# Folding the experts' weights on TensorE instead of GpSimd, with three small loads moved to the end of the loading order

## The chip, the cores and the metric

The kernel runs on the eight cores of one Trainium2 chip. Each core works on 4 of the 32 images and holds its own copy of all weights. The metric is the device time, in microseconds (us), of the slowest core. Engines are named as in the profile: PE is TensorE (PEld its weight loads), DVE is VectorE, ACT is ScalarE, POOL is GpSimd, SP is SyncE, which here only issues DMA transfers.

## The reference

For x of shape (32, 64, 64, 128), cut to what matters:

```
x = x + conv(layernorm(x))           # linear attention, 4 heads of 32, per image
  qkv = x @ w_qkv ; q = softmax over a head's 32 / sqrt(32) ; k = softmax over all 4096 tokens
  out = (q . (k^T v / n)) @ w_out + b_out
  out = (out - mean) * rsqrt(var + eps) * ln_scale
t = x as tokens
t = t + ffn(layernorm(t))            # 8 experts, the 2 with the largest router probability
  p = softmax(t @ router_w + router_b) ; expert_out = t @ expert_w[e] + expert_b[e]
  sum over the two of p_k / (p_1 + p_2) * expert_out
```

All inputs are float32. The last of the 128 rows of the experts' and the router's weights is handled apart: the kernel subtracts it from all other rows and puts the biases in its place. The normalised token sums to zero over its 128 channels, so channel 127 equals minus the sum of the others; a constant row can stand in its place and carry the biases.

## The kernel before, in words

**Tiling and slots.** A core's 16384 tokens are 32 macro tiles m of 512 tokens (4 tiles t of 128), 8 macro tiles to an image. The program is a software pipeline over slots n: in slot n a step named s works on macro tile n - LAG[s]. For each slot every engine has a written order of its steps (table ORDER); slots 0 to 2 are "boot", 3 to 7 "fill", 8 to 14 have an order each ("r8" to "r14"), 15 to 33 are "main", then "drain" and "tail". An engine executes its list strictly in order, so a step that waits on a semaphore holds all steps behind it.

**The steps that matter here.** `st1` (DVE, L860) takes the token statistics of the loaded tile xa. `rlog`, `rexp`, `nmean` (ACT, L556, L565, L572) turn them into 1/std and -mean. `xn1` (POOL, L699) normalises, `x1t` (PE, L359 on tile xn) transposes, `hi1` (ACT, L512) and `lo1` (DVE, L893) split into two float16 parts. `kt` (PE, L390 to L392) projects k; `kmax`, `bound` (DVE, L923, L932 or L935), `kexp` (ACT, L521), `ket` (PE, L359 on tile ket), `ke` (ACT, L533) and `ctx` (PE, L404) accumulate k^T x. The experts' matmuls (L479 to L481) start in slot 15; their products are weighed on DVE (L1012) and ACT (L605) and summed on POOL.

**The work done once.** The function `prepare(n)` of each engine does one-off work in the slots that the table PREPARE names:

- slot 0, DVE L788 to L810: largest |w_qkv|, then, after a wait for the three loads w_out, b_out and ln_scale (L792), the means of w_out and b_out, then the scale of w_qkv and its split into wq_h and wq_l. PE holds the transposes and broadcasts of that chain before its first slot (L343 to L346).
- slot 1, DVE: w_out and b_out times ln_scale, head_mask times a constant.
- slots 2, 3, 3, 4, POOL L675 and L676: after a wait for all four loads of experts' and router's weights (`w_in` at 64), subtract the last row from a quarter (256 columns) of the experts' weights; then the router's.
- slot 5, ACT: two DMAs write the biases into row 127. Slots 6 to 8, DVE and PE: the largest |weight|, the scale. Slot 9, POOL: four multiplications by the scale (L682). Slot 10, ACT: casts to float16 (L631). Slot 11, POOL: the low parts (L688). Slots 5 to 8, POOL: memsets of x2h and x2l.

**The loads.** SP issues xa(0), waits for w_qkv, issues xa(1) to xa(3), then the experts' weights (L316, 512 KB), the router's (L317), the last row of the experts' weights broadcast to 128 partitions (L318, 512 KB) and that of the router's (L320), then xa(4) and the rest. ACT's queue issues w_qkv, w_out, b_out and ln_scale (the last two broadcast to 128 partitions, 64 KB each).

Of the kernel before, what the change touches and what calls it, by code (L numbers as in the profile page):

```python
# [23 lines left out]
P = 128  # L24
# [26 lines left out]
PREPARE = dict(rows=(5, 6, 7, 8), wo=1, fold=(2, 3, 3, 4), cast=5, largest=6, top=7, scale=8, raw=9, high=10, mix=9, low=11, use=12)  # L51
# [6 lines left out]
        pe=("prepare x1t kt"),  # L58
        act=("nmean rlog rexp hi1 prepare"),
        pool=("xn1 prepare"),  # L60
        dve=("st1.0 st1.1 lo1 kmax prepare bound"),
    ),
    "fill": dict(
        pe=("kt ket prepare x1t cv mixp ctx cturn"),
        act=("kexp prepare shrink rlog ke nmean hi1 cn rexp cnt"),
        pool=("xn1 prepare"),
        dve=("st1.0 rk st1.1 mix kmax prepare cm bound lo1 csum"),
    ),
    "r8": dict(
        pe=("prepare kt mixp ket q x1t cv ctx cturn"),  # L70
        act=("shrink kexp rlog cn cnt nmean rexp prepare ke hi1"),
        pool=("prepare xn1"),
        dve=("st1.0 cm st1.1 kmax mix prepare bound qmax lo1 qsub rk csum"),
    ),
    "r9": dict(
        pe=("ket prepare kt cturn mixp x1t ctx q cv"),
        act=("kexp ke cnt qexp shrink rlog nmean rexp prepare cn hi1"),
        pool=("xn1 prepare"),
        dve=("st1.0 st1.1 kmax qsum bound lo1 mix rk qmax cm csum qsub prepare qr"),
    ),  # L80
    "r10": dict(
        pe=("x1t mixp ket kt ctx q cturn prepare qt cv"),
        act=("shrink prepare kexp hi1 ke qexp nmean rlog rexp cn cnt qtc"),
        pool=("prepare xn1 qn"),
        dve=("st1.0 prepare lo1 st1.1 kmax qsum csum qr rk bound mix qmax cm qsub"),
    ),
    "r11": dict(
        pe=("cv x1t q ket mixp kt o cturn prepare ctx qt"),
        act=("kexp hi1 qexp prepare ke cn rlog rexp qtc nmean cnt shrink"),
        pool=("xn1 qn prepare"),  # L90
        dve=("prepare st1.0 st1.1 lo1 cm qmax mix qsum qsub qr kmax st3.0 rk st3.1 bound csum"),
    ),
    "r12": dict(
        pe=("q qt prepare cturn o x1t mixp ket kt cv ctx"),
        act=("shrink qexp kexp qtc hi1 nmean ke rlog cnt prepare cn rexp"),
        pool=("qn xn1 prepare"),
        dve=("mix rk st1.0 x2.0 x2.1 x2.2 x2.3 qmax st2.0 st2.1 qsum cm st1.1 st3.0 st3.1 qr lo1 kmax prepare qsub bound "
            "csum"),
    ),
    "r13": dict(  # L100
        pe=("qt x1t q kt x2t o prepare rout ket cv ctx mixp cturn"),
        act=("cnt cn qexp prepare kexp qtc hi1 shrink hi2 ke rlog nmean rexp e2"),
        pool=("qn xn1 prepare xn2 gap"),
        dve=("x2.0 x2.1 x2.2 qsum x2.3 qr st1.0 qmax lo1 mix rk kmax lo2 st1.1 prepare st2.0 st2.1 top st3.0 st3.1 qsub "
            "bound topi csum oh cm"),
    ),
    "r14": dict(
        pe=("mixp q kt qt x1t o x2t ket rout cturn ctx cv prepare"),
        act=("kexp prepare cnt qexp hi1 qtc e2p shrink hi2 ke rlog rexp cn nmean e2"),
        pool=("qn xn1 prepare xn2 gb gc gate gap"),  # L110
        dve=("x2.0 qmax rk x2.1 x2.2 x2.3 qsum st1.0 st2.0 st2.1 kmax st3.0 bound lo1 lo2 st1.1 mix st3.1 r2 qr top qsub "
            "cm topi prepare csum oh"),
# [33 lines left out]
def metaformer_kernel(nc, x, w_qkv, w_out, b_out, ln_scale, router_w, router_b, expert_w, expert_b, out):  # L146
# [11 lines left out]
    with ctx:  # L158
# [15 lines left out]
        wr, wr_h, wr_l, wr_last = sb("wr", [P, E]), sb("wr_h", [P, E], F16), sb("wr_l", [P, E], F16), sb("wr_last", [P, E])  # L174
# [33 lines left out]
        we, we_last = prod_flat[:, 0:E * P], prod_flat[:, E * P:2 * E * P]  # L208
# [5 lines left out]
        px = ps("px", [P, 3 * 512])  # L214
        logit = t1[:, 0:T * E].rearrange("p (t e) -> p t e", t=T)
# [22 lines left out]
        def turned_k(m):  # L238
            return px[:, 1024:1536] if m < EARLY_K else t0[:, :]

        names = """rows zeroed wq_in wo_in w_in w_cast const maskd qmaxed qturned qtop qall qscaled qhigh qsplit
            folded emaxed eturned etop ediag eall escaled eraw ehigh esplit centred
# [61 lines left out]
        def _(sp):  # L304
            def load(m):
# [31 lines left out]
        def _(pe):  # L337
# [161 lines left out]
        def _(act):  # L499
            af = nc.scalar.activation  # L500
            act.dma_start(wq[:, :], w_qkv).then_inc(S["wq_in"], 16)
            act.dma_start(wo[:, 0:P], w_out).then_inc(S["wo_in"], 16)
            act.dma_start(bo[:, 0:P], b_out.partition_broadcast(P)).then_inc(S["wo_in"], 16)
            act.dma_start(ln_s[:, :], ln_scale.partition_broadcast(P)).then_inc(S["wo_in"], 16)
# [115 lines left out]
            def prepare(n):  # L620
                if n == 0:
                    act.wait_ge(S["qscaled"], 3)
                    af(wq_h[:, :], wq[:, 0:2 * P], ACT.Copy, scale=wscale[:, 0:1]).then_inc(S["qhigh"], 1)
                if n == PREPARE["cast"]:
                    act.wait_ge(S["folded"], 5)
                    act.dma_start(we[P - 1:P, :], expert_b.rearrange("e n -> (e n)").unsqueeze(0)).then_inc(S["w_cast"], 16)
                    act.dma_start(wr[P - 1:P, :], router_b.unsqueeze(0)).then_inc(S["w_cast"], 16)
                if n == PREPARE["high"]:
                    act.wait_ge(S["escaled"], 3)
                    act.wait_ge(S["eraw"], 2)  # L630
                    nc.scalar.copy(we_h[:, :], we).then_inc(S["ehigh"], 1)  # L631
                    nc.scalar.copy(wr_h[:, :], wr[:, :]).then_inc(S["ehigh"], 1)
                if n == PREPARE["use"]:
                    act.wait_ge(S["rows"], 4)
                    act.wait_ge(S["esplit"], 2)
# [6 lines left out]
        def _(pool):  # L642
# [14 lines left out]

            hm = head_mask[:, :].rearrange("p (h k) -> p h k", h=HEADS)
# [7 lines left out]
            quarters = [slice(k * 2 * P, (k + 1) * 2 * P) for k in range(E // 2)]  # L666

            def prepare(n):
# [4 lines left out]
                for q, at in zip(quarters, PREPARE["fold"]):  # L673
                    if n == at:
                        pool.wait_ge(S["w_in"], 16 * 4)  # L675
                        gp.tensor_tensor(we[:, q], we[:, q], we_last[:, q], ALU.subtract).then_inc(S["folded"], 1)  # L676
# [380 lines left out]
```

## Time and profile before

| what | value |
|---|---|
| time, median of 3 runs | 431.79 us (431.15 to 432.83) |
| the profiled execution | 431.64 us |
| span of its slowest core, core 3 | 429.9 us |
| spans of the other cores | 427.7 to 429.6 us |
| busy share of the span: PE, DVE, POOL, ACT | 91%, 93%, 83%, 78% |
| mean granted clock of the cores | 0.975 to 0.998 |

The span runs from the first to the last instruction of a core; 1.7 us of the profiled execution lie outside it. The shares are means over stages that differ: the opening (slots 0 to 14, the first 88 us or so) has long stretches in which engines wait for one another, the main part from 100 to 400 us is nearly full on PE and DVE. The change touches only the opening.

### The profile page before, as it was taken

To read this page: it belongs to the slowest core of one execution; us is meant where nothing else is said; L and a number is where in the kernel's file an instruction comes from. 1 tells how busy PE (TensorE), PEld (TensorE's weight loads), DVE (VectorE), ACT (ScalarE), POOL (GpSimd) and SP (SyncE) were. 2 spreads that over 40 slices of the span, in tenths; PEclk is the share of its full clock that TensorE was granted. 3 is DMA by queue.
4 is the path that set the end of the run, shared out by engine and by line. 5 is a ranking of instruction groups with operands and counts; after the bars stand their busy time and mean duration, and the time that the engine had idled before them with its cause. 6 is when DMAs were issued, how large, how long until landed. Compare 5 with 4: busy or idle time off the path is not lost. (4 is left out here: it accounts for less than half of the span.)

```text
span 429.9 us, 10930 instructions; the slowest of 8 cores (427.7 to 429.9 us)
## 1 busy us (share of the span) xinstructions
PE 390.2 (91%) x2698; PEld 254.5 (59%) x2698; DVE 397.8 (93%) x1530; ACT 333.4 (78%) x1045; POOL 358.3 (83%) x568
## 2 busy tenths in 40 slices
PE   3479788789999999999999999999999999999883
PEld 3247666666666666666667666666665555544321
DVE  1669889999999999999999999999999999999987
ACT  1267756669998899999988999998887776777773
POOL 3188755549999899999998999998889888888973
PEclk9599899999999999999999999999999999999998
DMA  5723211000211112111111111000000000010011
GB/s 113 146 72 79 71 26 51 25 2 2 50 50 52 49 52 51 50 50 52 36 44 44 28 52 51 26 26 27 25 27 27 26 27 27 25 49 27 27 49 49
DMA packets 12369, 18.92 MB, mean 44 GB/s; under 512 B 1427, under 2 KB 4243, under 8 KB 12308
## 3 DMA queue, kind: packets, MB, share of 16 engines
q1 hardware_dynamic: 11728, 17.84, 14.5%
q10 hardware_dynamic: 580, 0.40, 0.6%
q8 instruction: 23, 0.38, 0.4%
q14 instruction: 38, 0.31, 0.3%
HBM read 9.84 MB, written 8.39 MB: 42 GB/s over the span
## 5 line engine op out<-in xcount | busy, mean ns | idle before, releaser
L605 ACT ACTIVATE prod<-px,gate 128x128 f32<-128x128 f32 x512 | 149.8, 399 | 14.0 <-PE px L481 12.7
L1012 DVE SCALAR_TENSOR_TENSOR acc<-px,gate,acc 128x128 f32<-128x128 f32 x324 | 110.5, 341 | 1.4
L479 PE MATMUL px<-we_h,x2h 128*128 128x512 f16 x256 | 96.9, 378 | 5.6 <-DVE acc L1012 4.5
L481 PE MATMUL px<-we_h,x2l 128*128 128x512 f16 x256 | 97.0, 379 | 0.0
L480 PE MATMUL px<-we_l,x2h 128*128 128x512 f16 x256 | 96.9, 379 | 0.0
L751 POOL TENSOR_TENSOR prod<-prod 128x1280 f32<-128x1280 f32 (+1 forms) x31 | 84.0, 2710 | 4.8 <-ACT prod L605 4.7
L699 POOL TENSOR_SCALAR xn<-xa,nmean,rs 128x128 f32<-128x128 f32 x128 | 55.6, 449 | 18.9 <-ACT rs L565 16.8
L716 POOL TENSOR_SCALAR xn<-x,nmean,rs 128x128 f32<-128x128 f32 x128 | 55.4, 448 | 1.0 <-ACT rs L565 1.0
L441 PE MATMUL pq<-mix,qt 128*128 128x256 f32 x224 | 54.6, 387 | 0.3
L479 PEld LDWEIGHTS px<-we_h,x2h 128*128 128x128 f16 x256 | 24.8, 97 | 39.8 <-issue 30.8
L359 PE MATMUL t<-ident,xn 128*128 128x128 f32 x256 | 40.0, 280 | 9.1 <-POOL xn L699 8.6
L441 PEld LDWEIGHTS pq<-mix,qt 128*128 128x128 f32 x224 | 40.6, 190 | 8.7 <-issue 3.0
L759 POOL TENSOR_TENSOR prod<-prod 128x640 f32<-128x640 f32 (+1 forms) x31 | 45.0, 1451 | 0.7
L481 PEld LDWEIGHTS px<-we_h,x2l 128*128 128x128 f16 x256 | 24.9, 97 | 30.3
L775 POOL TENSOR_TENSOR acc<-acc,prod 128x512 f32<-128x512 f32 x31 | 39.3, 1267 | 3.1 <-DVE acc L1012 0.6
L1012 DVE SCALAR_TENSOR_TENSOR acc<-px,gate,x 128x128 f32<-128x128 f32 x108 | 37.2, 344 | 3.3 <-PE px L481 2.5
L706 POOL TENSOR_TENSOR qn<-qe,qr 128x512 f32<-128x512 f32 x32 | 33.5, 1047 | 7.4 <-DVE qr L918 7.4
L359 PEld LDWEIGHTS t<-ident,xn 128*128 128x128 f32 x256 | 29.8, 144 | 16.3 <-POOL xn L699 10.5
L404 PE MATMUL t<-xn,ke 128*128 128x129 f32 x256 | 36.9, 287 | 1.7 <-ACT ke L533 1.1
L404 PEld LDWEIGHTS t<-xn,ke 128*128 128x128 f32 x256 | 32.1, 195 | 4.0 <-ACT ke L533 3.8
L886 DVE SCALAR_TENSOR_TENSOR x<-pq,rs,xa 128x128 f32<-128x128 f32 x112 | 33.8, 339 | 0.0
L480 PEld LDWEIGHTS px<-we_l,x2h 128*128 128x128 f16 x256 | 24.9, 97 | 10.3
(151 smaller groups left out, 938.9 us busy)
## 6 DMA issues: line engine op xcount, KB each, us to landing
xa<-in_x SPq DMA_DIRECT2D x32, 256.0 KB, 3.5
out<-acc SPq DMA_DIRECT2D x31, 256.0 KB, 2.3
prod<-in_L_ffn_expert_w SPq DMA_DIRECT2D x2, 512.0 KB, 9.7
out<-acc SPq DMA_DIRECT2D x2, 128.0 KB, 1.7
wq<-in_L_conv_w_qkv ACTq DMA_DIRECT2D x1, 192.0 KB, 3.4
wo<-in_L_conv_w_out ACTq DMA_DIRECT2D x1, 64.0 KB, 3.1
bo<-in_L_conv_b_out ACTq DMA_DIRECT2D x1, 64.0 KB, 6.4
ln_s<-in_L_conv_ln_scale ACTq DMA_DIRECT2D x1, 64.0 KB, 9.2
```

Source lines behind the costliest of these rows:

```text
L359: last = nc.tensor.transpose(dst[:, tile_of(t)], src(t), ident[:, :])
L404: last = mm(ctx_ps(m), ke[:, m % 2, tile_of(t)], xn1[:, m % XN, t, :], start=(t == 0), stop=(t == T - 1))
L441: last = mm(attention_banks(m)[:, t * 2 * P:(t + 1) * 2 * P], qt[:, m % 2, tile_of(t)], mix[:, b % 2, :], start=True, stop=True)
L479: mm(bank, hi, we_h[:, w], start=True, stop=False)
L480: mm(bank, hi, we_l[:, w], start=False, stop=False)
L481: mm(bank, lo, we_h[:, w], start=False, stop=True).then_inc(S["exps" if half else "expv"], 1)
L605: last = af(prod[:, m % 2, e, tile_of(t)], unit_bank(m, 2 * t + 1)[:, e * P:(e + 1) * P], ACT.Copy, scale=gate[:, m % 2, t, HALF + e:HALF ...
L699: last = gp.tensor_scalar(xn1[:, m % XN, t, 0:P], xa[:, m % XA, tile_of(t)], nmean[:, n % 2, LN1 + t:LN1 + t + 1], rs[:, n % 2, LN1 + t:LN ...
L716: last = gp.tensor_scalar(xn2[:, m % 2, tile_of(t)], x2[:, m % X2, tile_of(t)], nmean[:, n % 2, LN2 + t:LN2 + t + 1], rs[:, n % 2, LN2 + t ...
L751: gp.tensor_tensor(prod[:, r, 0:2, groups], prod[:, r, 0:2, groups], prod[:, r, 2:4, groups], ALU.add).then_inc(S["pairs"], 1)
L759: gp.tensor_tensor(prod[:, r, 0, groups], prod[:, r, 0, groups], prod[:, r, 1, groups], ALU.add).then_inc(S["ysum"], 1)
L1012: v.scalar_tensor_tensor(out=a, in0=unit_bank(m, 2 * t)[:, e * P:(e + 1) * P], scalar=gate[:, m % 2, t, e:e + 1], in1=x2[:, m % X2, tile_o ...
```

## The change

The experts' weights are folded by TensorE: a constant matrix `fold` (the identity with its last row and column replaced so that it subtracts the last row) times the weights, plus `last_row` (a one-row matrix) times the biases, accumulated in PSUM, in four quarters in slots 3 to 6. The broadcast loads of the last rows go; the biases are loaded as single rows. The scaled values are then read from PSUM by ACT in slot 9 (four activations: float16 and float32 of both weights), POOL subtracts them in quarters in slots 10, 11, 11, 12. w_out, b_out and ln_scale are loaded on SP's queue behind the experts' weights; their means are taken by DVE in slot 5, and POOL centres them in slot 6 and scales them in slot 8 (four and three instructions of at most 128x128). POOL's memsets of x2h and x2l go to slots 1, 2, 3 and 7. All orders of boot, fill and r8 to r14 are new; main, drain and tail stay.

```diff
-PREPARE = dict(rows=(5, 6, 7, 8), wo=1, fold=(2, 3, 3, 4), cast=5, largest=6, top=7, scale=8, raw=9, high=10, mix=9, low=11, use=12)
+PREPARE = dict(rows=(1, 2, 3, 7), mean=5, centre=6, wo=8, fold=(3, 4, 5, 6), largest=7, top=8, scale=9, high=9, mix=9, free=10, low=(10, 11, 11, 12), use=12)
     "boot": dict(
-        pe=("prepare x1t kt"),
-        act=("nmean rlog rexp hi1 prepare"),
+        pe=("kt x1t prepare"),
+        act=("hi1 rlog nmean rexp prepare"),
+        pool=("prepare xn1"),
+        dve=("st1.0 st1.1 kmax prepare bound lo1"),
     "fill": dict(
+        pe=("prepare cv cturn mixp ket kt x1t ctx"),
+        act=("prepare kexp ke nmean rlog cnt cn shrink hi1 rexp"),
         pool=("xn1 prepare"),
-        dve=("st1.0 rk st1.1 mix kmax prepare cm bound lo1 csum"),
+        dve=("rk st1.0 st1.1 mix prepare kmax bound lo1 csum cm"),
     "r9": dict(
+        pe=("cturn ket prepare mixp cv kt x1t q ctx"),
+        act=("cn shrink kexp qexp nmean rlog hi1 rexp ke cnt prepare"),
...
# SP
-            sp.dma_start(we_last.rearrange("c (e n) -> c e n", e=E),
-                         expert_w[:, P - 1, :].partition_broadcast(P)).then_inc(S["w_in"], 16)
-            sp.dma_start(wr_last[:, :], router_w[P - 1, :].partition_broadcast(P)).then_inc(S["w_in"], 16)
+            sp.dma_start(be[:, :], expert_b.rearrange("e n -> (e n)").unsqueeze(0)).then_inc(S["w_in"], 16)
+            sp.dma_start(br[:, :], router_b.unsqueeze(0)).then_inc(S["w_in"], 16)
+            sp.dma_start(wo[:, 0:P], w_out).then_inc(S["wo_in"], 16)
+            sp.dma_start(bo[:, 0:P], b_out.partition_broadcast(P)).then_inc(S["wo_in"], 16)
+            sp.dma_start(ln_s[:, :], ln_scale.partition_broadcast(P)).then_inc(S["wo_in"], 16)
# PE, prepare(n)
+                for k, at in enumerate(PREPARE["fold"]):
+                    if n == at:
+                        if k == 0:
+                            pe.wait_ge(S["foldm"], 2)
+                            pe.wait_ge(S["zeroed"], 3)
+                            pe.wait_ge(S["w_in"], 16 * 4)
+                            mm(folded_wr, fold[:, :], wr[:, :], start=True, stop=False)
+                            mm(folded_wr, last_row[:, :], br[:, :], start=False, stop=True)
+                        quarter = slice(k * 2 * P, (k + 1) * 2 * P)
+                        mm(folded_we[:, quarter], fold[:, :], we[:, quarter], start=True, stop=False)
+                        mm(folded_we[:, quarter], last_row[:, :], be[:, quarter], start=False, stop=True).then_inc(S["folded"], 1)
+                if n == PREPARE["free"]:
+                    pe.wait_ge(S["ehigh"], 1)
# ACT, prepare(n)
-                if n == PREPARE["cast"]:
-                    act.wait_ge(S["folded"], 5)
-                    act.dma_start(we[P - 1:P, :], expert_b.rearrange("e n -> (e n)").unsqueeze(0)).then_inc(S["w_cast"], 16)
                 if n == PREPARE["high"]:
+                    act.wait_ge(S["escaled"], 2)
+                    af(we_h[:, :], folded_we, ACT.Copy, scale=wscale[:, 1:2])
+                    af(wr_h[:, :], folded_wr, ACT.Copy, scale=wscale[:, 2:3])
+                    af(we, folded_we, ACT.Copy, scale=wscale[:, 1:2])
+                    af(wr[:, :], folded_wr, ACT.Copy, scale=wscale[:, 2:3]).then_inc(S["ehigh"], 1)
# POOL, prepare(n)
-                        pool.wait_ge(S["w_in"], 16 * 4)
-                        gp.tensor_tensor(we[:, q], we[:, q], we_last[:, q], ALU.subtract)
-                    for q in quarters:
-                        last = gp.tensor_scalar(we[:, q], we[:, q], wscale[:, 1:2], None, ALU.mult)
+                if n == PREPARE["centre"]:
+                    gp.tensor_scalar(mean_w[:, :], mean_w[:, :], 1.0 / P, None, ALU.mult).then_inc(S["centred"], 1)
...
+                if n == PREPARE["wo"]:
+                    for w in (wo, bo):
+                        gp.tensor_tensor(w[:, P:2 * P], w[:, 0:P], ln_s[:, :], ALU.mult).then_inc(S["centred"], 1)
# DVE, slot 0
-                dve.wait_ge(S["wo_in"], 16 * 3)
-                v.tensor_reduce(mean_w[:, 0:1], wo[:, 0:P], op=ALU.add, axis=AX_X)
-                v.tensor_reduce(mean_w[:, 1:2], bo[:, 0:P], op=ALU.add, axis=AX_X).then_inc(S["centred"], 1)
```

## Rows read from the trace of the kernel before

**Rows 1.** The page's 40 slices of the span (10.7 us each): DVE busy, clock.
```profile
DVE  1669889999999999999999999999999999999987
PEclk9599899999999999999999999999999999999998
```
**Rows 2.** Timeline of DVE, boot (start, duration, what, idle before and releaser).
```profile
11.40 0.29 DVE L793 TENSOR_REDUCE mean_w<-wo 128x1 f32<-128x128 f32 x1 [6.11 <-DMA ln_s<-in_L_conv_ln_scale]
...
11.80 0.27 DVE L796 TENSOR_REDUCE row_max<-px 1x1 f32<-1x128 f32 x1
...
13.79 0.48 DVE L809 SCALAR_TENSOR_TENSOR wq_l<-wq,wscale,wq_h 128x256 f16<-128x256 f32 x1 [0.19 <-ACT wq_h L623]
14.19 0.76 DVE L860 BATCH_NORM_STATS2 st<-xa 128x6 f32<-128x256 f32 x2
```
**Rows 3.** Timeline of POOL, core 3, slots 1 and 2.
```profile
15.81 1.94 POOL L699 TENSOR_SCALAR xn<-xa,nmean,rs 128x128 f32<-128x128 f32 x4 [8.22 <-ACT rs L565]
...
22.35 0.73 POOL L676 TENSOR_TENSOR prod<-prod 128x256 f32<-128x256 f32 x1 [4.61 <-DMA wr_last<-in_L_ffn_router_w]
```
**Rows 4.** The same instruction on core 1.
```profile
22.09 0.72 POOL L676 TENSOR_TENSOR prod<-prod 128x256 f32<-128x256 f32 x1 [7.06 <-DMA wr_last<-in_L_ffn_router_w]
```
**Rows 5.** Timeline of SP's DMA issues, 8 to 18 us.
```profile
8.39 0.80 SPq L317 DMA_DIRECT2D wr<-in_L_ffn_router_w  x1
...
9.96 4.71 SPq L320 DMA_DIRECT2D wr_last<-in_L_ffn_router_w  x1
...
14.71 3.39 SPq L309 DMA_DIRECT2D xa<-in_x  x2
```
**Rows 6.** DMA issues by line (KB each, us from issue to landing).
```profile
wr<-in_L_ffn_router_w SPq DMA_DIRECT2D x1, 4.0 KB, 7.8
wr_last<-in_L_ffn_router_w SPq DMA_DIRECT2D x1, 4.0 KB, 12.3
```
**Rows 7.** Landing of L309's loads issued after w_qkv: core 3, then core 5.
```profile
DMA to landing us min/median/max: 8.2/8.3/8.5
DMA to landing us min/median/max: 3.6/3.9/4.3
```
**Rows 8.** Timeline of PE, slots 3 to 5.
```profile
24.85 0.66 PE L359 MATMUL t<-ident,xn 128*128 128x128 f32 x4 [1.69 <-POOL xn L699]
...
28.88 1.16 PE L404 MATMUL t<-xn,ke 128*128 128x129 f32 x8
30.33 0.38 PE L390 MATMUL pq<-x1h,wq_h 128*128 128x512 f16 x1 [0.29 <-issue]
...
30.97 0.60 PE L359 MATMUL px<-ident,ket 128*128 128x128 f32 x4
```
**Rows 9.** Timelines of ACT and POOL, one cycle of the fill slots.
```profile
28.91 0.59 ACT L512 CAST x1h<-t 128x512 f16<-128x512 f32 x1
29.40 0.30 ACT L565 ACTIVATE rs<-lnv,ln_xs 128x4 f32<-128x4 f32 x1
...
29.80 1.73 POOL L699 TENSOR_SCALAR xn<-xa,nmean,rs 128x128 f32<-128x128 f32 x4 [0.78 <-ACT rs L565]
```
**Rows 10.** Groups by form, PE, 0 to 110 us (count, busy us, mean ns, idle).
```profile
L441 PE MATMUL px<-mix,qt 128*128 128x256 f32 x32 | 7.7, 385 | 0.1
```
**Rows 11.** Timeline of DVE: statistics of slot 4, first experts' product.
```profile
26.97 0.76 DVE L860 BATCH_NORM_STATS2 st<-xa 128x6 f32<-128x256 f32 x2
...
89.19 0.35 DVE L1012 SCALAR_TENSOR_TENSOR acc<-px,gate,x 128x128 f32<-128x128 f32 x1 [0.72 <-PE px L481]
```
**Rows 12.** Windows: length, busy us (count) of PE, PEld, DVE, ACT, POOL, clock, DMA.
```profile
50.00:62.00 12.00, 10.86 (x72) 8.24 (x70) 8.98 (x22) 6.25 (x13) 7.06 (x12) 0.86 0.19 45
```
**Rows 13.** Timelines of POOL, ACT and PE, slots 9 and 10.
```profile
43.88 3.64 POOL L682 TENSOR_SCALAR prod<-prod,wscale 128x256 f32<-128x256 f32 x4
...
47.89 1.05 ACT L631 CAST we_h<-prod 128x1024 f16<-128x1024 f32 x1 [0.18 <-POOL wr L684]
...
49.57 0.66 PE L359 MATMUL t<-ident,xn 128*128 128x128 f32 x4 [1.92 <-POOL xn L699]
```

More of the change, by code:

```diff
@@ L66 @@
+        act=("prepare kexp ke nmean rlog cnt cn shrink hi1 rexp"),
         pool=("xn1 prepare"),
-        dve=("st1.0 rk st1.1 mix kmax prepare cm bound lo1 csum"),
+        dve=("rk st1.0 st1.1 mix prepare kmax bound lo1 csum cm"),
     ),
     "r8": dict(
[L70 to L73, printed above, removed]
+        pe=("prepare kt ket x1t cturn q ctx cv mixp"),
@@ L74 @@
+        act=("kexp ke rlog nmean hi1 prepare shrink cnt cn rexp"),
+        pool=("xn1 prepare"),
+        dve=("st1.0 st1.1 prepare mix rk kmax qmax bound qsub csum cm lo1"),
     ),
     "r9": dict(
[L76 to L79, printed above, removed]
+        pe=("cturn ket prepare mixp cv kt x1t q ctx"),
@@ L80 @@
+        act=("cn shrink kexp qexp nmean rlog hi1 rexp ke cnt prepare"),
+        pool=("prepare xn1"),
+        dve=("st1.0 rk st1.1 prepare qmax kmax qsub bound cm lo1 qsum csum mix qr"),
     ),
     "r10": dict(
[L82 to L85, printed above, removed]
+        pe=("q x1t ket kt ctx qt cturn prepare mixp cv"),
@@ L86 @@
+        act=("shrink kexp hi1 ke rlog qexp rexp nmean cn cnt qtc prepare"),
+        pool=("xn1 qn prepare"),
+        dve=("st1.0 lo1 st1.1 qmax mix kmax csum rk qsum bound cm qr qsub prepare"),
     ),
     "r11": dict(
[L88 to L91, printed above, removed]
+        pe=("x1t kt q mixp cturn ket o ctx qt cv prepare"),
@@ L92 @@
+        act=("cn kexp hi1 qexp shrink prepare ke rlog cnt nmean rexp qtc"),
+        pool=("xn1 prepare qn"),
+        dve=("st1.0 lo1 cm prepare qmax mix rk qsum st1.1 qr kmax bound st3.0 st3.1 qsub csum"),
     ),
     "r12": dict(
[L94 to L98, printed above, removed]
+        pe=("q mixp cv cturn qt ket x1t o kt ctx prepare"),
@@ L99 @@
+        act=("kexp qexp shrink qtc ke prepare cn hi1 nmean rlog cnt rexp"),
+        pool=("prepare qn xn1"),
+        dve=("rk st1.0 x2.0 x2.1 qmax x2.2 x2.3 prepare st1.1 st2.0 qsum st2.1 qr mix lo1 st3.0 st3.1 qsub cm kmax csum "
+            "bound"),
     ),
     "r13": dict(
[L101 to L105, printed above, removed]
+        pe=("qt q mixp kt x1t prepare cturn x2t o cv ket rout ctx"),
@@ L106 @@
+        act=("qexp kexp qtc shrink hi1 cn hi2 cnt ke rlog nmean e2 prepare rexp"),
+        pool=("qn xn1 xn2 gap prepare"),
+        dve=("st1.0 x2.0 qmax x2.1 x2.2 rk x2.3 qsum st2.0 kmax st1.1 bound st2.1 lo1 lo2 st3.0 st3.1 top qr cm topi qsub "
+            "prepare oh mix csum"),
     ),
     "r14": dict(
-        pe=("mixp q kt qt x1t o x2t ket rout cturn ctx cv prepare"),
-        act=("kexp prepare cnt qexp hi1 qtc e2p shrink hi2 ke rlog rexp cn nmean e2"),
-        pool=("qn xn1 prepare xn2 gb gc gate gap"),
@@ L111 @@
-        dve=("x2.0 qmax rk x2.1 x2.2 x2.3 qsum st1.0 st2.0 st2.1 kmax st3.0 bound lo1 lo2 st1.1 mix st3.1 r2 qr top qsub "
-            "cm topi prepare csum oh"),
+        pe=("kt cv qt prepare x1t q x2t mixp o ket rout cturn ctx"),
+        act=("kexp prepare qexp qtc e2p hi1 shrink hi2 cn ke cnt nmean rlog e2 rexp"),
+        pool=("qn xn1 xn2 gb prepare gc gate gap"),
+        dve=("x2.0 x2.1 cm x2.2 qsum kmax x2.3 r2 st1.0 st2.0 st2.1 st1.1 lo1 qmax lo2 st3.0 rk st3.1 bound top qr qsub "
+            "topi csum prepare mix oh"),
@@ L664, in _ @@
             pool.wait_ge(S["const"], 5)
-            quarters = [slice(k * 2 * P, (k + 1) * 2 * P) for k in range(E // 2)]
             def prepare(n):
```

107 lines of the change are left out of this document (49 added, 58 removed).

## The prediction

> **What bounds the kernel now.** I read the page's slices first. DVE is full (9 tenths) in nearly every slice from 64 us to the end and half idle before; the clock stands at 0.5 in the second slice and dips in the fifth [rows 1]. The main part is bound by DVE and PE together, and the change does not touch its orders. So the question is how much earlier the main part can start than now: its first experts' product is weighed at 89.19 us [rows 11], and what the opening gains should reach the end in full, because nothing behind it waits for a clock of its own.
>
> In the opening two waits stand out. DVE waits 6.11 us, until 11.40, for the last of w_out, b_out and ln_scale [rows 2]; behind that wait on DVE stand the scale of w_qkv and the statistics of tile 1. Then POOL waits 4.61 us, until 22.35, for the last of the experts' loads [rows 3]; behind it stands xn1(2), 1.73 us long [rows 9], and PE waits for it until x1t(2) at 24.85 [rows 8]. The second wait is the one that counts: core 1 had its small loads early, reached the same instruction sooner, waited 7.06 us there and went on at 22.09 [rows 4]. All cores leave this gate within a couple of us. Taking away the first wait alone would gain almost nothing; both go here.
>
> From there the fill slots run in a cycle of about 3.4 us: 0.40 from rexp (29.40) to xn1 (29.80), 1.73 for xn1, 0.66 for x1t, 0.49 from hi1 to the next rexp, and the handovers [rows 8, 9]. The new order keeps hi1 ahead of rexp in the fill slots, so the cycle stays the floor of slots 4 to 7.
>
> **The change part by part.** I compare one event, the start of x1t(2), now 24.85.
>
> *Boot chain without the waits.* DVE's idle time began at 11.40 - 6.11 = 5.29. With 0.6 us for PE's transpose of the one column of maxima (estimate, the size of the 0.66 for four transposes [rows 8]) row_max starts at 5.9 instead of 11.80. From there to the end of wq_l it takes 13.79 + 0.48 - 11.80 = 2.5 us [rows 2]; the centring of w_out between lies beside ACT's work and frees nothing. So wq_l ends at 8.4 and st1(1) runs 8.4 to 9.2, if xa(1) is there. From the end of st1(1) to the start of xn1(1) it takes 15.81 - 14.95 = 0.85 us now [rows 2, 3]; ACT has hi1(0) first in the new order, which adds little. xn1(1) 10.1 to 12.0, x1t(1) 1.1 at half clock (estimate, at most twice the 0.66), hi1(1) 0.5, statistics chain 0.8: xn1(2) can start at 14.5 and x1t(2) at 16.3. That is 8.5 us earlier than now, were there no fold.
>
> When is xa(1) there? On core 3 the three loads behind w_qkv took 8.2 to 8.5 us, on core 5 3.6 to 3.9 (4.3 the longest) [rows 7]. Issued near 4.2, that is 7.9 to 12.6. The broadcasts that ran beside them on ACT's queue are now behind, so I take 8.4; at 12.5 the boot chain would be 4 us later, x1t(2) at 20.3.
>
> *The experts' loads.* PE now waits for w_in itself, at the head of slot 3, in front of ket(0), kt(1) and x1t(2), with ACT's ke(0) and DVE's kmax(1) behind those. The new last loads are two single rows behind the router's, which was issued at 8.39 and took 7.8 us: 16.2 [rows 5, 6]. The old last one was issued at 9.96 behind a 512 KB broadcast and took 12.3: 22.3. The biases can land with the router's load (16.2, or 14 if the missing broadcasts help) or, at worst, as late as the old last one. I take 16.
>
> *The folds.* The nearest row for a float32 matmul of 256 columns is L441: 32 records, 7.7 us, 0.24 us each, two records a matmul [rows 10]. A quarter is two matmuls, so four records, 1.0 us at full clock and 2.0 at half; the router's part adds four records of 8 columns, about 0.3 us (estimate; bounds 0.1 and 1.0, by four of the 256-column ones). In slot 3: 1.3 us at full clock, 2.6 at half. Then ket (0.6) and kt (0.64 from its start at 30.33 to ket at 30.97) [rows 8]. x1t(2) starts at 16 + 1.3 + 1.2 = 18.5 at full clock, 16 + 2.6 + 2.5 = 21.1 at half. PE's clock was at half in the second slice after it had stood idle [rows 1]; it will have idle stretches here too. I take the middle, 19.6: 5.2 us earlier than now; ends 3.7 and 6.4, and 8.4 if the loads land early.
>
> In slots 4 to 6 one fold of 1.0 us stands between ctx and kt. ctx starts at 28.88 for 1.16 and kt at 30.33 [rows 8], so 0.3 us of PE's idle time covers a part of the fold, and up to 0.5 us if matmuls overlap it; x1t hardly waited for xn1 (29.80 + 1.73 = 31.53 against ket's end at 31.57 [rows 8, 9]), so what sticks out of the cover moves the cycle: 0.5 us a slot, three slots, 1.5 us (ends 0 and 3.0).
>
> *What leaves POOL and what comes.* The four subtractions in slots 2 to 4 (0.73 each), hidden but for the first, go. The multiplications of slot 9, 3.64 us [rows 13], kept xn1(9) waiting and x1t(9) on PE with it, 1.92 us of PE idle until 49.57, after which the fifth slice shows the lower clock [rows 1]. In 50 to 62 us DVE was busy 8.98 of 12 us [rows 12]: up to 3 us of bubble that the shorter POOL list may give back. I take 1.2 us of it (ends 0 and 3.0), the nearest to PE's 1.92 less what the mixing of the first image needs anyway. Centring and scaling of w_out on POOL are seven instructions of at most 0.45 us (a quarter of xn1's 1.73 [rows 9]) in two slots in which POOL works 1.73 of 3.4 us: hidden; without the cover up to 3.0 us. The memsets move into boot, where POOL idles: nothing.
>
> *ACT.* Slot 9 had one cast of 1.05 us [rows 13] and a small one; it gets a second of each size: +1.25 us on an engine that has room, but at the end of slot 9, ahead of slot 10's shrink, kexp and hi1. I take 0.4 us (ends 0 and 1.25). The bias DMAs leave ACT: nothing. PE's new wait for these reads, in slot 10, stands ahead only of the mixing and cv: nothing, up to 0.5.
>
> *DVE.* Two means of 0.29 us each [rows 2] move from slot 0 into slot 5, where the cycle leaves DVE some 0.6 us idle: nothing, up to 0.6.
>
> *Orders of slots 8 to 14.* Same steps in another sequence; DVE is near its floor except in 50 to 62. Taken at nothing, ends -2 and +2.5, the size of one head-of-line wait such as the 1.92 above on either side.
>
> **Sum.** 5.2 - 1.5 + 1.2 - 0.4 = 4.5 us, plus some 0.5 for the early landing that I left out: 5.0. 431.64 - 5.0 = 426.6. The profiled execution stands 0.15 below the median of the runs; I forecast 426.7.
>
> A rule weighed against it: the Trainium skill, "DMA: Bandwidth & Descriptors", section "Issuing engines are not separate DMA queues", says that transfers run on the same 16 engines and interleave whichever engine issued them. By that the move from ACT's queue to SP's saves no transfer time, only its place in the sequence; the difference between cores 3 and 5 [rows 7] fits a contention of that kind. It would leave the sum alone if xa(1) is no longer slowed, and take 4 us off the boot chain (not off the gate) if it is.
>
> **Rivals.**
>
> *1. The next load is late.* xa(4) was issued at 14.71 [rows 5] and used at 26.97 [rows 11]. Now it stands behind wo, bo and ln_s on SP's queue. Issued near 12 and taking the 8.2 of rows 7 it lands at 20; st1(4) wants it at 26.97 - 5.2 = 21.8. If the broadcasts hold it to 23.5, 1.7 us are lost, and if the next are late as well, the gain is down to 2.5 to 3: 428.9. For it: transfers of that stretch took 8 us. Against: 512 KB less stand in front. The Trainium skill, same page, section "Queues, rings and completion order", has each DMA engine consume a queue's descriptors in ring order, so what is issued first must be read first; the trace's router load, small and yet 7.8 us on its way [rows 6], agrees.
>
> *2. More comes back.* The loads land at 14, PE stays at the full clock, the bubble of 50 to 62 closes: x1t(2) at 16.8 (8.0 gained), - 1.0, + 2.5, - 0: 9.5 less 1 for other losses, 8.5 us: 423.1. For it: core 5's loads and PE at 1.0 from 23 us on; against: the idle stretches remain.
>
> *3. The orders take it back.* A 2.3 us block on ACT at the end of slot 9 and new sequences in slots 8 to 14, where DVE has hardly a gap: two head-of-line waits of 1.9 each leave 1.2 us: 430.5, no change that can be told.
>
> *4. The gate moves to PE and gets worse.* The last load still lands at 22.3, since small transfers take as long as what is around them. Then fold 2.6 and ket and kt 2.5 at half clock follow it before x1t(2): 27.4 against 24.85, plus 1.5 in slots 4 to 6: 4 us lost, less 1.2 of the bubble: 434.5. It decides when the loads land later than 24.85 - 5.1 - 0.3 = 19.4. Against it: the 512 KB broadcast that preceded the old last load is gone.
>
> **Chances.** Forecast 0.56, rival 1 0.14, rival 2 0.14, rival 3 0.10, rival 4 0.06. A change within 0.5% (2.2 us, about what a measurement of this kernel can tell) is 429.6 to 434.0. Faster: forecast, rivals 1 and 2 less their tails, 0.82. Same: rival 3 and edges of others, 0.12. Slower: rival 4, 0.06. The likeliest case alone spans 424.7 to 428.7; the 8-in-10 range takes in rivals 1 and 2: 422.5 to 430.0.
>
> **What would show it.** Right: no DVE wait in slot 0 (row_max near 6), PE, not POOL, waiting for w_in until about 16, x1t(2) near 19.6, fill slots of 3.6 to 3.9 us, first experts' product weighed near 84, and the stretch from there to the end unchanged. Wrong: w_in after 19; DVE waiting for xa(1) to 12 or for xa(4); fill slots over 4.3 us; new gaps on DVE in slots 9 to 14; the main part longer than before.

## The result, and the profile after

The changed kernel takes 428.92 us (median of 4 runs, 428.43 to 429.21) against 432.13 us before; the ratio is 0.9928, 95% interval 0.9908 to 0.9948, that is 3.1 us or 0.7% faster. The prediction was 426.7 us with a range of 422.5 to 430.0: the direction and the range held, the gain was 5.0 us forecast and 3.1 measured. In the profiled executions, which the following compares, the device time went from 431.64 to 428.43 and the span of core 3 from 429.9 to 426.7 us.

The slices of the page of the changed kernel (10.7 us each) answer to [rows 1]: DVE is busier in the first slice, 4 tenths instead of 1, and less busy in the second, 4 instead of 6. The granted clock reads 9 tenths or more everywhere, which turns out not to be the whole story.

```profile
DVE  4469799999999999999999999999999999999987
PEclk9999999999999999999999999999999999999998
```

DVE's timeline in boot (start, duration, instruction, idle time before it and what ended it) answers to [rows 2]. The wait for the small loads is gone: row_max at 5.93 instead of 11.80, and tile 1's statistics at 8.33 instead of 14.19, with the tile there in time.

```profile
5.93 0.28 DVE L813 TENSOR_REDUCE row_max<-px 1x1 f32<-1x128 f32 x1 [0.59 <-PE px L349]
...
8.33 0.75 DVE L867 BATCH_NORM_STATS2 st<-xa 128x6 f32<-128x256 f32 x2
...
85.40 0.35 DVE L1021 SCALAR_TENSOR_TENSOR acc<-px,gate,x 128x128 f32<-128x128 f32 x1 [0.72 <-PE px L486]
```

The last of these lines is the first experts' product, 3.79 us earlier than in [rows 11]. PE's timeline answers to [rows 8]:

```profile
12.58 0.43 PE L495 MATMUL pq<-wr,fold 128*128 128x8 f32 x2
12.94 0.59 PE L496 MATMUL pq<-br,last_row 1*128 1x8 f32 x2
13.46 1.22 PE L498 MATMUL px<-prod,fold 128*128 128x256 f32 x2
14.62 1.22 PE L499 MATMUL px<-be,last_row 1*128 1x256 f32 x2
15.76 1.11 PE L364 MATMUL px<-ident,ket 128*128 128x128 f32 x4
16.67 0.63 PE L395 MATMUL pq<-x1h,wq_h 128*128 128x512 f16 x1
...
17.95 1.06 PE L364 MATMUL t<-ident,xn 128*128 128x128 f32 x4
...
22.67 0.38 PE L395 MATMUL pk<-x1h,wq_h 128*128 128x512 f16 x1
...
28.27 0.60 PE L498 MATMUL px<-prod,fold 128*128 128x256 f32 x2
28.80 0.69 PE L499 MATMUL px<-be,last_row 1*128 1x256 f32 x2
29.42 0.66 PE L364 MATMUL px<-ident,ket 128*128 128x128 f32 x4
29.92 0.38 PE L395 MATMUL pk<-x1h,wq_h 128*128 128x512 f16 x1
```

Three things are to be seen. The folds start right after x1t(1), without any wait: on core 3 the experts' loads had landed by 12.4 us (PE waited for them on core 4 alone, 0.39 us, until 12.79). The first fold, with ket and kt behind it, takes 5.4 us up to x1t(2), at half rate: a matmul of 512 columns takes 0.63 us at 16.67 and 0.38 at 22.67. And in slot 6 (28.27 on) PE runs without a gap.

Where the gain was made and given back, event by event (starts in us; the last column is the mean over the eight cores):

| event | core 3 before | core 3 after | gained so far, core 3 | gained so far, mean |
|---|---|---|---|---|
| x1t(2) | 24.85 | 17.95 | 6.9 | 5.9 |
| statistics of slot 4 | 26.97 | 20.98 | 6.0 | 5.9 |
| statistics of slot 7 | 37.32 | 32.69 | 4.6 | 5.1 |
| statistics of slot 10 | 49.77 | 47.21 | 2.6 | 3.1 |
| mix of the first image | 59.49 | 55.72 | 3.8 | 3.7 |
| first experts' product | 89.19 | 85.40 | 3.8 | 3.7 |
| end of the span | 429.9 | 426.7 | 3.2 | 3.0 |

Over the eight cores the first experts' product moved from 88.57 to 84.83 us in the mean.

### The profile page after: what moved, and what is told of

It is laid out like the page before. It is cut to its first block and busy times, and to the rows that moved or that the text cites. A ratio compares the mean times of both kernels' runs of the same rounds, so it can differ in the third digit from the quotient of the medians.

```text
span 426.7 us, 10965 instructions; the slowest of 8 cores (425.2 to 426.7 us)
## 1 busy us (share of the span) xinstructions
PE 396.1 (93%) x2718; PEld 259.0 (61%) x2718; DVE 396.8 (93%) x1526; ACT 332.5 (78%) x1047; POOL 355.1 (83%) x567
```

## Experiments

### The first wait alone

Theory: the landing of the experts' last load is the gate, so the first wait by itself is worth nothing. Rival: both waits add up.

```diff
-PREPARE = dict(rows=(5, 6, 7, 8), wo=1,
+PREPARE = dict(rows=(5, 6, 7, 8), wo=3,
# DVE, slot 0
-                dve.wait_ge(S["wo_in"], 16 * 3)
-                v.tensor_reduce(mean_w[:, 0:1], wo[:, 0:P], op=ALU.add, axis=AX_X)
...
# DVE, scale_wo(), now in slot 3: this wait, the means, the centring, then as before
```

> The kernel before with only the first wait gone: DVE takes the means of w_out and b_out, centres and scales them in slot 3 instead of slots 0 and 1. Loads, their queues and POOL's folds stay. Theory (the gate is the landing of the experts' last load): row_max starts near 6 us instead of 11.80, but POOL still waits at its first subtraction until about 22, x1t(2) stays near 24.85 us and the time stays within 0.5 us of before (ratio 1.000). Rival (the waits add up): 5.9 us of the first wait reach the end, ratio 0.986.

Measured: ratio 1.0015 (1.0001 to 1.003), no gain; the 0.6 us more fit the longer main part of which the section on the prediction speaks. POOL's timeline of the slowest core, core 7, shows the same wait as [rows 3], only longer, since what precedes it came sooner (row_max at 6.76):

```profile
23.24 0.72 POOL L676 TENSOR_TENSOR prod<-prod 128x256 f32<-128x256 f32 x1 [7.07 <-DMA wr_last<-in_L_ffn_router_w]
```

x1t(2) is at 24.3 on core 3 and between 21.6 and 25.7 on the others. On DVE another wait came forward as well: with the broadcasts still early, the statistics of tile 1 start at 9.2 to 12.8 us, 0.9 to 3.7 us after DVE was ready for them. Either way a wait of 6.1 us was worth nothing, because POOL's later gate did not move.

### Keeping the first wait

The changed kernel, with the three loads early and DVE waiting for them in slot 0, so that only POOL's wait is gone:

```diff
 # ACT's queue, behind w_qkv
+            act.dma_start(wo[:, 0:P], w_out).then_inc(S["wo_in"], 16)
+            act.dma_start(bo[:, 0:P], b_out.partition_broadcast(P)).then_inc(S["wo_in"], 16)
+            act.dma_start(ln_s[:, :], ln_scale.partition_broadcast(P)).then_inc(S["wo_in"], 16)
 # DVE, slot 0, behind the maximum of w_qkv
+                mean_w_out()
```

> The changed kernel with the three small loads early on ScalarE's queue and DVE's wait for them and the two means back in slot 0; so only the second wait, POOL's, is removed, and the folds are on PE. Theory (the first wait becomes the bound once the second is gone, worst on the cores where ln_scale lands last): row_max near 9 to 12, x1t(2) at 20.5 to 24, main part starts 0.5 us later to 2 us earlier than before; ratio 0.996 to 1.001, above the 0.9981 of early loads without the wait. Rival (the wait hides behind tile 1's late landing, which the same loads cause): as with early loads alone, 0.998, x1t(2) within 0.3 us of it.

Measured: 1.0033 (1.0015 to 1.005), slower than before. row_max is at 9.0 to 11.5 and x1t(2) at 21.0 to 23.5 on the eight cores, 22.2 in the mean against 24.1 before, and not within 0.3 us of the 20.5 with early loads alone (next section), so the rival is out; but the first experts' product is at 89.07 in the mean against 88.57, because the folds and the slots behind x1t(2) cost 2.4 us more than they did, which is more than the 1.9 gained. The ratio lies above the 0.996 to 1.001 that was expected: 0.5 us are the later first product, and most of the rest is the longer main part. So neither edit that removes one wait gains anything, the second of them with the price of the folds on PE and of the new orders in it, and the gain is that of removing both.

### The small loads early, without a wait for them

The diff above without its last line.

> The changed kernel with w_out, b_out and ln_scale issued again on ScalarE's queue right behind w_qkv; all else as changed. Theory (the broadcasts beside them slowed tile 1 to 3 and the experts' weights on core 3): xa(1) lands near 12 instead of before 8.3, st1(1) moves from 8.3 to about 12 on core 3, x1t(2) from 17.95 to 20 or later, and 1 to 2.5 us of the gain go: ratio to before 0.995 to 0.998. Rival (their place does not matter once nobody waits for them early): times as the changed kernel, ratio 0.993.

Measured: 0.9981 (0.9966 to 0.9996), against 0.9928 with the loads late: 2.3 us of the 3.1 depend on the place of three loads of 64 KB for which nobody waits. DVE's timeline of core 1, its slowest, shows by which way:

```profile
7.84 0.48 DVE L821 SCALAR_TENSOR_TENSOR wq_l<-wq,wscale,wq_h 128x256 f16<-128x256 f32 x1 [0.58 <-ACT wq_h L638]
12.78 0.76 DVE L867 BATCH_NORM_STATS2 st<-xa 128x6 f32<-128x256 f32 x2 [4.46 <-DMA xa<-in_x]
```

DVE has wq_l done at 8.3 and then waits 4.46 us for tile 1. On the eight cores st1(1) is at 9.2 to 12.8 us instead of 8.0 to 8.7. The three tiles behind w_qkv take 8.4 to 9.0 us to land on this core and 7.4 to 7.9 on core 3; in the changed kernel, on core 3:

```profile
DMA to landing us min/median/max: 2.8/3.1/3.9
```

That answers to the 8.2 to 8.5 of [rows 7]. So transfers issued by ScalarE slow those issued by SyncE: the move saved no transfer, it changed who comes first, and the bound of 4 us for tile 1 was the right size on the worst core. The rule of the Trainium skill weighed in the prediction ("DMA: Bandwidth & Descriptors", "Issuing engines are not separate DMA queues"), that transfers interleave on the same engines whichever engine issued them, agrees with this. All three loads were moved together, two broadcasts and one plain load; which of them does it was not separated.

### Half of the folds in slots 4 to 6

```diff
+                        if k:
+                            mm(folded_we[:, quarter], fold[:, :], we[:, quarter], start=True, stop=True).then_inc(S["folded"], 1)
+                            continue
```

> The changed kernel without the one-row bias matmuls of quarters 2 to 4 (those experts' biases are left out of the result); about half of the PE time of the folds in slots 4 to 6. Theory (PE is the bound of slots 4 to 6 in the changed kernel, 3.62 us a slot against 3.37 before): the cycle falls back to 3.37 in slots 5 and 6 (0.25 us each) and slot 4 loses about 0.9 us: first experts' product 1.0 to 1.4 us earlier than 85.40 on core 3, ratio to before 0.990. Rival (slots 8 to 10 set the start of the main part and swallow it): no more than 0.3 us.

The kernel leaves out the biases of the experts in quarters 2 to 4.

Measured: 0.9898 (0.987 to 0.9926), against 0.9928. On core 3 the first experts' product is at 83.59 instead of 85.40; in the mean of the cores 84.18 instead of 84.83. The statistics of slots 5, 6 and 7 are 3.36 us apart instead of 3.62, as the theory has it, and PE waits again (on ACT's ket for 0.2 us) in slots 4 to 6. The intervals of the two ratios overlap, so the end is less sure than the slots: there the cycle is PE's, at 0.26 us a slot, and slot 4 takes 3.2 to 3.8 us instead of 3.7 to 4.5. Part of it is lost again at once: slot 7 takes 3.83 us where it took 3.58.

### DVE's bound ahead of qmax in slots 8 and 9

```diff
-        dve=("st1.0 st1.1 prepare mix rk kmax qmax bound qsub csum cm lo1"),
+        dve=("st1.0 st1.1 prepare mix rk kmax bound qmax qsub csum cm lo1"),
-        dve=("st1.0 rk st1.1 prepare qmax kmax qsub bound cm lo1 qsum csum mix qr"),
+        dve=("st1.0 rk st1.1 prepare kmax bound qmax qsub cm lo1 qsum csum mix qr"),
```

> The changed kernel with DVE's bound ahead of qmax in slot 8 and kmax, bound ahead of qmax in slot 9. Theory (of the 4.63 us that st1(7) gained, 2.1 are lost by st1(10) because bound and kmax stand behind qmax, which waits for q; kexp, ket and all of PE follow late): st1(10) moves from 47.2 to 45.5 to 46.5 and the first experts' product from 85.4 to 84.0 to 84.9; ratio to before 0.989 to 0.992. Rival (DVE is full from slot 11 on and what is lost there is made up): no more than 0.3 us at the end, ratio 0.993.

Measured: 0.9917 (0.989 to 0.9945). From the statistics of slot 9 to those of slot 10 it takes 5.2 us instead of 6.1, as wanted, but the first experts' product is at 84.90 us in the mean of the cores, where the changed kernel has 84.83. Boot was slower by chance in this run (x1t(2) 0.5 us later in the mean), so I count from the statistics of slot 9: 0.9 us are won up to slot 10, 0.6 of them are gone by the mix of the first image, and less than 0.3 is left at the product. The rival holds in the main.

### The orders of slots 10 to 14

```diff
# the entries r10 to r14 of ORDER as in the kernel before; for example
-        pool=("xn1 qn prepare"),
+        pool=("prepare xn1 qn"),
```

> The changed kernel with the orders of slots 10 to 14 of the kernel before; boot, fill, slots 8 and 9 and all one-off work stay as changed. Theory (slots 8 and 9 lose, the new orders of slots 10 to 14 do not matter much: between st1(7) and the first experts' product the changed kernel takes 52.7 us, the one before 51.9): 52 to 53.5 us for that stretch, ratio to before 0.990 to 0.995. Rival (the new orders of 10 to 14 are worth a microsecond or more): 54 us or more, ratio 0.996 or more.

Measured: 1.0067 (1.0039 to 1.0095), slower than before by 2.9 us and than the changed kernel by 6. POOL's timeline on core 3 shows the largest piece:

```profile
46.13 0.20 POOL L706 TENSOR_TENSOR wr_l<-wr,wr_h 128x8 f16<-128x8 f32 x1 [5.65 <-ACT wr L644]
```

The old order has POOL's one-off work ahead of xn1 in slot 10, and the one-off work that now stands there waits for ACT's scaled weights. That wait is a mismatch of an old order with new one-off work, not a merit of the new orders; so the test was made again with POOL's `prepare` last in slot 10.

> The changed kernel with the orders of slots 10 to 14 of before, but POOL's one-off work behind xn1 in slot 10. With the old order POOL waited there for ScalarE's scaled weights for 5.6 us ahead of xn1(9). Theory (that one position is the cost of the old orders): the first experts' product is at 85 to 87 us instead of 92.4 on core 3, ratio to before 0.992 to 0.997. Rival (the other new orders matter as well): 88 or later, ratio over 0.999.

Measured: 0.9976 (0.9962 to 0.9991). The first experts' product is at 88.05 on core 3 (86.4 to 88.1 on all), between the two expectations. Of the 6 us that the old orders cost, some 4 are that one position; the other 2 are the remaining differences of slots 10 to 14 (from the mix at 56.53 to the product it is 31.5 us on core 3, in the changed kernel 29.7). Which of these slots it is was not separated. So the new orders of slots 10 to 14 are worth some 2 us to the changed kernel.

### Keeping PE at its full rate

PE stood at half rate until about 20 us. The dummies are matmuls of the identity with ones into a PSUM region that is not in use:

```diff
+            def keep_warm(times):
+                for _ in range(times):
+                    mm(px[:, 4 * P:5 * P], ident[:, :], ones[:, :], start=True, stop=True)
             pe.wait_ge(S["qtop"], 1)
...
+            keep_warm(1)             # 2 in the second kernel; behind the broadcast of the maximum
...
+                if n == 1:
+                    keep_warm(3)     # 6 in the second kernel; behind x1t(0)
```

> The changed kernel with four idle-filling 128x128 float32 matmuls on PE in boot (one behind the broadcast of the maximum, three behind x1t(0)). PE runs at half rate (0.63 us instead of 0.38 for a 512-column matmul) until about 20 us in the changed kernel. Theory (it stays slow because of its idle stretches up to 10 us): it reaches the full rate before slot 3, the first fold takes 1.7 instead of 3.4 us, x1t(2) comes 1 to 2.5 us earlier than 17.95 and so does the first experts' product; ratio to before 0.988 to 0.991. Rival (the rate rises at the same time whatever is added): times as the changed kernel, or up to 0.3 us later for the extra matmuls; ratio 0.993.

> The same with eight extra matmuls (two and six), 3.4 us at half rate, more than PE's idle time there. Theory: full rate by slot 2 or 3, gain as with four or a little more, 0.988 to 0.991. Rival: no earlier full rate and kt(0) about 1.2 us later, x1t(2) hardly later than 17.95 since xn1 paces it; ratio 0.993 to 0.996.

Measured: 0.9908 (0.988 to 0.9935) with four, 0.9897 (0.9865 to 0.9929) with eight; both intervals overlap that of the changed kernel. With four no core changed its rate early: x1t(2) 18.0 to 18.7. With eight, x1t(2) is at 15.8 to 16.2 on cores 1 to 6 and at 18.3 and 17.4 on cores 0 and 7. The full rate did not last on core 0, the slowest, as PE's timeline shows:

```profile
8.13 1.50 PE L352 MATMUL px<-ones,ident 128*128 128x128 f32 x12
9.74 0.38 PE L400 MATMUL pk<-x1h,wq_h 128*128 128x512 f16 x1
...
11.48 0.66 PE L369 MATMUL t<-ident,xn 128*128 128x128 f32 x4 [0.93 <-POOL xn L726]
13.00 0.38 PE L504 MATMUL pq<-wr,fold 128*128 128x8 f32 x2 [0.87 <-DMA br<-in_L_ffn_router_b]
...
17.04 0.63 PE L400 MATMUL pq<-x1h,wq_h 128*128 128x512 f16 x1
```

The 512-column matmul takes 0.38 us at 9.74, PE then stands idle 0.93 and 0.87 us, and the next one takes 0.63. Core 5 fell back later, at 15.3 us, core 7 at 16.1. Idle stretches of this length do not bring the fall each time: core 6 stood idle for 0.87 and 0.87 us in the same two places and kept its rate there. What makes the difference between the cores stays open. Eight more were put into these two gaps:

```diff
             def turn_x1(m):
+                if m == 1:
+                    keep_warm(4)
...
+                if n == 2:
+                    keep_warm(4)
```

> As the kernel with eight extra matmuls, with eight more: four ahead of x1t(1) and four behind it, where PE still stood idle for about 1 us each. Theory (with eight, all cores reached the full rate at 6.6 us but cores 0, 5 and 7 fell back to half in slot 3 after those idle stretches, and the slowest core sets the time): no core falls back, x1t(2) 15.5 to 16.5 and the first experts' product 81.5 to 82.7 on all eight cores, ratio to before 0.984 to 0.987. Rival (the fall has another cause): one or more cores still at 84 to 85, ratio 0.989 to 0.991.

Measured: 426.01 us, ratio 0.9868 (0.9847 to 0.9889), 2.6 us faster than the changed kernel and clear of its interval. x1t(2) is at 15.5 to 17.2 and the first experts' product at 81.3 to 83.2 on all cores, and no core falls back in slots 3 to 5. No kernel of the study is faster. The first fold, on core 3:

```profile
13.40 0.70 PE L509 MATMUL px<-prod,fold 128*128 128x256 f32 x2
14.03 0.69 PE L510 MATMUL px<-be,last_row 1*128 1x256 f32 x2
14.65 0.66 PE L369 MATMUL px<-ident,ket 128*128 128x128 f32 x4
```

A quarter takes 1.25 us from start to start, where the changed kernel needs 2.3.

With folds in slots 3, 3, 4, 5:

```diff
-PREPARE = dict(rows=(1, 2, 3, 7), mean=5, centre=6, wo=8, fold=(3, 4, 5, 6), largest=7,
+PREPARE = dict(rows=(1, 2, 3, 7), mean=5, centre=6, wo=8, fold=(3, 3, 4, 5), largest=7,
```

> As the kernel with sixteen extra matmuls, with the four folds in slots 3, 3, 4, 5 instead of 3, 4, 5, 6. Theory (in slot 3 PE waits for the loads and for xn1(2) anyway, so a second fold there is about half hidden, and slot 6 falls back to 3.37 us): 0.1 to 0.7 us faster than with sixteen alone. Rival (all folds stand on PE's path wherever they are): the same within 0.2 us, x1t(2) 1.1 us later and slot 6 no shorter in sum.

Measured: 0.9924 (0.9897 to 0.9951), 2.4 us slower than with sixteen dummies and folds in 3 to 6. x1t(2) is 1.4 us later on core 3 (17.2 against 15.8) and cores 2, 4, 5 and 7 are at 18.5 to 19.0. Slot 6 did become shorter (3.4 us), but slot 7 grew from 3.6 to 3.8 us. The second fold of slot 3 is not hidden: on the cores that kept the full rate x1t(2) follows the first fold after 4.18 us, where it was 2.92, so it costs its full 1.26 us, near the 1.1 of the rival. The four late cores fell back to half rate, as core 5 shows:

```profile
15.15 0.69 PE L510 MATMUL px<-be,last_row 1*128 1x256 f32 x2
15.78 0.70 PE L509 MATMUL px<-prod,fold 128*128 128x256 f32 x2
16.41 0.69 PE L510 MATMUL px<-be,last_row 1*128 1x256 f32 x2
17.03 0.78 PE L369 MATMUL px<-ident,ket 128*128 128x128 f32 x4
17.60 0.63 PE L402 MATMUL pq<-x1h,wq_h 128*128 128x512 f16 x1
```

No idle time stands before this fall; two quarters of folds do, half of them one-row matmuls. Whether it is these was not tried. Core 0 ran the same matmuls within 0.02 us of core 5 from 11.1 to 17.0 us and kept its rate.

With seven more dummies around the mixing of the first image:

```diff
# turn_context, context_values of the first image, and turn_x1
+                    if b == 0:
+                        keep_warm(3, 8)
...
+                    if b == 0:
+                        keep_warm(2, 8)
...
+                if m == 10:
+                    keep_warm(2, 8)
```

> As the kernel with sixteen extra matmuls, with seven more where PE stands idle around the mixing of the first image (three ahead of cturn, two ahead of cv in slot 10, two ahead of x1t(10) in slot 11). With sixteen, the granted clock in 44 to 54 us was 0.83 on cores 0, 1 and 5 and 1.00 on the others, and those cores needed 1 to 1.7 us more up to the mix. Theory (the idle stretches there bring the clock down): no core under 1.00 there, the first experts' product at 81.2 to 82.9 on all cores, ratio to before 0.982 to 0.986. Rival (the extra matmuls delay cturn and cv by what they cost, and the clock falls anyway or did not matter): ratio 0.987 or above.

Measured: 0.9874 (0.9853 to 0.9896), the same as with sixteen. The windows of core 0 from 44 to 54 us (length, busy us and count of PE, PEld, DVE, ACT, POOL, clock, DMA share, GB/s), first with sixteen, then with twenty-three:

```profile
44.00:54.00 10.00, 8.22 (x48) 5.72 (x48) 6.63 (x17) 5.66 (x14) 6.33 (x11) 0.83 0.13 33
```

```profile
44.00:54.00 10.00, 9.17 (x67) 6.92 (x67) 7.93 (x20) 6.96 (x17) 6.47 (x11) 1.00 0.17 52
```

The clock no longer falls there on any core, and from x1t(2) to the mix every core now needs 36.0 us, where with sixteen cores 0, 1 and 5 needed 37.3 to 37.7. But boot was 0.6 us later in the mean in this run (x1t(2) 16.8 against 16.2), on cores that reached the full rate later in boot and ran more of its dummies at half. The theory held for the clock and its price, and the forecast of the ratio did not: 0.982 to 0.986 was expected.

## Why the prediction was right where it was, and where its steps missed

**What bounds it: held.** Neither wait alone is worth anything, the two together are. This was read from the fact that core 1, early at the first wait, lost it all at the second [rows 2, 4], and the first two experiments show it from both sides. "The second wait is the one that counts" is half of it: with that wait gone and the first kept, the first becomes the bound (row_max at 9.0 to 11.5 us).

**Boot chain: held.** wq_l was to end at 8.4, it ends at 8.41; st1(1) 8.4, measured 8.33; xn1(2) 14.5, measured 14.03. The small loads did slow tile 1, and their new place took that away, as taken (8.4) and not as bounded (12.5).

**Landing of the loads: mis-sized.** 16 us was taken from the router's row [rows 6]; the bias rows had landed by 12.4 on core 3, and where PE did wait for them, in this kernel and those made from it with the same loads, at 14.4 at the latest. That row had itself been measured behind the broadcasts, so the bound belonged to the state that the change removes. Rival 4 rested on the same row and is out; the load of tile 4 (rival 1) was never waited for.

**Folds in slot 3: mis-sized the other way.** 1.3 to 2.6 us was forecast, 3.2 from 12.58 to 15.76 measured, at half rate. That the one-row matmuls cost as much as the full ones (1.22 us a pair at 14.62 against 1.22 at 13.46) was in the sum; the size of a record was not right, 2.3 us for a quarter instead of 2.0, and the router's part took 0.9 us instead of 0.6. The two misses cancel in part: x1t(2) came at 17.95 where 19.6 was forecast.

**Folds in slots 4 to 6: within the bounds, wrong in shape.** 1.5 us was forecast as 0.5 a slot. Slots 5 and 6 took 3.62 each, 0.26 more than the 3.36 without the bias matmuls. On core 3, 2.3 us were lost between x1t(2) and the statistics of slot 7, 1.9 of them before the statistics of slot 5; in the mean of the cores it was 0.7, because core 3 took less than the mean for this stretch before (12.5 us against 13.2) and more after (14.7 against 13.9). Slot 4 falls into the stretch at half rate, which the prediction had ended with slot 3.

**Slots 7 to 14: the step that failed.** 1.2 us was to come back as the bubble of 50 to 62 us, with nothing for the new orders and 0.4 for ACT, that is a net gain of 0.8 from slot 7 to the main part. Measured is a net loss of 0.8: 4.6 gained at slot 7, 3.8 at the first experts' product (in the mean a loss of 1.4). The bubble did come back on core 3: from the statistics of slot 10 to the mix it takes 8.51 us instead of 9.72, and DVE was busy 10.25 us of 50 to 62, better than the 8.98 of [rows 12]; in the mean of the cores 0.65 us came back. No run shows that it was POOL's 3.64 us that gave it. The loss stands ahead of it, in slots 7 to 9, which the sum had at 0.4: they take 14.52 us instead of 12.45, and 2.07 more in the mean too. DVE was busy only 10.88 of 37 to 50, where it had 12.30 before, and 1.4 of the 2.07 us fall in slot 9, where DVE waits for a late q ahead of kmax and bound:

```profile
43.67 0.69 DVE L905 TENSOR_REDUCE qmax<-pq 128x16 f32<-128x512 f32 x1 [1.25 <-PE pq L383]
```

Moving bound ahead of qmax won 0.9 us of this back and lost most of it by the mix. The orders, taken at nothing, are thus two terms: those of slots 10 to 14 are worth some 2 us, as the old ones in their place showed, and slots 7 to 9 lose as much; how the loss divides between their orders and ACT's block was not tested. ACT's block is as priced, 1.13 us each for the two large copies:

```profile
44.15 1.13 ACT L641 ACTIVATE we_h<-px,wscale 128x1024 f16<-128x1024 f32 x1
...
45.30 1.13 ACT L643 ACTIVATE prod<-px,wscale 128x1024 f32<-128x1024 f32 x1
```

**The main part: taken as unchanged, 0.6 us longer.** From the first experts' product to the end it took 340.7 us on core 3 before and 341.3 after, 340.2 to 340.7 and 340.8 to 341.3 on all cores. The first experiment, which is the kernel before with a few instructions of DVE moved, also has 340.9 to 341.3, and every other kernel of the study 340.8 to 341.4; for the kernel before there is one trace. So this 0.6 us is not the folds': it comes without them too. On core 3 the larger pieces are 0.2 us near 160 us, 0.35 near 333 (DVE waits 0.40 us for POOL's gate once, which it did not before), 0.15 near 375 and 0.2 behind the last product of the experts; 0.3 is won between. What causes it stays open.

In sum: 6.9 instead of 5.2 at x1t(2), less 2.3 instead of 1.5, less 0.8 instead of plus 0.8, less 0.6 instead of nothing, and the 0.5 for an early landing that had been added on top: 3.2 in place of 5.0. In the mean of the cores it is 5.9, less 0.7, less 1.4, less 0.7: 3.0. That the total fell inside the range owes something to misses of opposite sign, more at x1t(2) and less behind it. Two readings were off without weight in the sum: the middle of 18.5 and 21.1 is 19.8, not 19.6, and the slices of [rows 1] have DVE at 8 to 9 tenths from 32 us on, so it was not half idle up to 64.

## What to carry to other kernels

When several engines wait in an opening, compare cores: one that was early at the first wait and left the second with the others tells which gate counts, before any of them is worth a change. A transfer for which nobody waits can still cost, by its place ahead of one that somebody needs. After a gate has gone, look at the rate of PE in durations of one and the same matmul, and fill its short idle stretches if it runs at half: sixteen idle matmuls gained 2.6 us on top of the 3.1 of the change itself. And where an order of steps is new, price each slot of it: two terms of 2 us lay behind a "nothing" here.

## What the runs showed of the hardware beyond what was expected

- PE's rate is not always in the clock record. Over 5 to 26 us of the changed kernel the record says 1.00, with matmuls of 512 columns at 0.63 us up to 18 us and at 0.38 from 22 us on. The windows of core 3:

```profile
5.00:26.00 21.00, 18.37 (x74) 12.17 (x73) 10.74 (x29) 9.05 (x27) 9.94 (x23) 1.00 0.49 122
```

  From start to start of two such matmuls it is 0.43 and then 0.22 us, so these are the two levels of 1.2 and 2.4 GHz by their durations. PE had stood idle for 0.66 and 1.45 us, at 7 and 9 us, before that stretch, and idle stretches of 0.93 and 0.87 us preceded a fall in the kernel with eight dummies on core 0; core 6 of that kernel had 0.87 twice and did not fall there, and with the folds in slots 3, 3, 4, 5 four cores fell with no idle stretch before it. The Trainium skill, "TensorE: Matmul & The Clock Gate", section "Seeing it yourself", warns that the trace's own events of this clock have been seen to be unreliable; the 1.00 here agrees.
- A float32 matmul with one row (K = 1) of 256 columns takes as long as one with 128 rows, 1.22 us for its two records at half rate and 0.6 to 0.7 at full.
- Three loads of 64 KB, two of them broadcasts to 128 partitions, issued beside 256 KB tiles raise the tiles' time to landing from 2.8 to 3.9 us to 7.4 to 7.9 us on core 3.
